# Direct gathers for the first eight mixes, block searches moved among the tiles, and a set-by-set order of window gathers on GpSimd

## What was changed

The first eight tiles' mixes are gathered from the table straight into their place, one indirect DMA for a tile, and the others go through DRAM as before. The input load has four parts instead of three. The angles are computed first on VectorE, the searches for the eight blocks of the window move into slots 8 to 15 of the first stage, and their indices are spread in slot 19; the mask computations of ScalarE move into the slots too. In the window stage GpSimd issues one old gather and then the fresh gather of the set three behind.

```diff
+BEHIND = 3
...
+DIRECT = [(0, 1), (1, 2), (2, 4), (4, 8)]
+EARLY = 8
+SPREAD = 19
...
+            sp.dma_start(mix_i, spread_mix).then_inc(s_spm, 16)
...
+            sp.dma_start(xall[:, 0:2, :], xv[:, 0:2, :]).then_inc(s_x[0], 16)
...
-            sp.dma_start(xall[:, 0:NT // 4, :], xv[:, 0:NT // 4, :]).then_inc(s_x[0], 16)
+            sp.dma_start(xall[:, 2:EARLY, :], xv[:, 2:EARLY, :]).then_inc(s_x[1], 16)
             sp.wait_ge(s_mixg[0], 16)
             sp.dma_start(d_w[0], xmix[:, :]).then_inc(s_mixd[0], 16)
             sp.wait_ge(s_mixd[0], 16)
-            sp.dma_start(wc[:, :, :], mixv[0]).then_inc(s_mix[0], 16)
-            sp.wait_ge(s_w23s, 1)
-            sp.dma_start(d_w23.rearrange("s (c d) -> c s d", c=T), wsubj[:, 3]).then_inc(s_w23d, 16)
+            sp.dma_start(wc[:, EARLY:NT, :], mixv[0][:, EARLY:NT, :]).then_inc(s_mix[0], 16)
 
             for k in range(2):
                 sp.wait_ge(s_itemg[k], 16)
                 sp.dma_start(newv[2 * k], items[:, k]).then_inc(s_items, 16)
-            sp.dma_start(xall[:, NT // 4:NT // 2, :], xv[:, NT // 4:NT // 2, :]).then_inc(s_x[1], 16)
-            sp.dma_start(xall[:, NT // 2:NT, :], xv[:, NT // 2:NT, :]).then_inc(s_x[2], 16)
+            sp.dma_start(xall[:, EARLY:NT // 2, :], xv[:, EARLY:NT // 2, :]).then_inc(s_x[2], 16)
+            sp.dma_start(xall[:, NT // 2:NT, :], xv[:, NT // 2:NT, :]).then_inc(s_x[3], 16)
+            sp.wait_ge(s_w23s, 1)
+            sp.dma_start(d_w23.rearrange("s (c d) -> c s d", c=T), wsubj[:, 3]).then_inc(s_w23d, 16)
...
+            def mix_rows(q):
+                for n in range(*DIRECT[q]):
+                    pool.indirect_dma_start(out=wc[:, n, :], out_offset=None, in_=w0.rearrange("n c d -> (n c) d"),
+                                            in_offset=bass.IndirectOffsetOnAxis(ap=mixrow_i[:, n:n + 1], axis=0),
+                                            bounds_check=w0.shape[0] * T - 1, oob_is_err=False).then_inc(s_direct[q], 16)
+
+            def item_blocks(k):
+                pool.indirect_dma_start(out=items[:, k], out_offset=None, in_=blockv,
+                                        in_offset=bass.IndirectOffsetOnAxis(ap=smalli[:, 16 + SPAN + 2 * k:17 + SPAN + 2 * k], axis=0),
+                                        bounds_check=NCACHE - 1, oob_is_err=False).then_inc(s_itemg[k], 16)
+
+            pool.wait_ge(s_mixr, 1)
+            mix_rows(0)
+            mix_rows(1)
+            pool.wait_ge(s_row, 1)
+            pool.indirect_dma_start(out=tab_i, out_offset=None, in_=tables,
+                                    in_offset=bass.IndirectOffsetOnAxis(ap=row_i, axis=0),
+                                    bounds_check=tables.shape[0] - 1, oob_is_err=False).then_inc(s_tab, 16)
+            mix_rows(2)
...
+                if k == EARLY:
+                    pool.wait_ge(s_mix[0], 16)
+                    add_eye(EARLY, NT)
+                    pool.wait_ge(s_eye, len(DIRECT) + 1)
...
-                        pool.wait_ge(s_tidx, 1)
+                        pool.wait_ge(s_tok, 1)
...
+            def first_mix(q):
+                a, b = DIRECT[q]
+                pool.wait_ge(s_direct[q], 16 * (b - a))
+                add_eye(a, b)
+
             pool.wait_ge(s_cst, 16)
-            pool.wait_ge(s_mix[0], 16)
-            add_eye(0, 4)
-            pool.wait_ge(s_eye, 1)
-            expand(wbd[0], wc[:, 0, :], s_wbd)
-            expand(wbd[1], wc[:, 1, :], s_wbd)
-            add_eye(4, NT)
-            pool.wait_ge(s_eye, 2)
+            for q in range(2):
+                first_mix(q)
+                pool.wait_ge(s_eye, q + 1)
+                expand(wbd[q], wc[:, q, :], s_wbd)
+            pool.wait_ge(s_tab, 16)
+            for k in range(2):
+                item_blocks(k)
+            mix_rows(3)
+            for q in (2, 3):
+                first_mix(q)
+            pool.indirect_dma_start(out=biasg, out_offset=None, in_=bias,
+                                    in_offset=bass.IndirectOffsetOnAxis(ap=sub_i, axis=0),
+                                    bounds_check=SUBJ - 1, oob_is_err=False).then_inc(s_biasg, 16)
+            pool.wait_ge(s_eye, len(DIRECT))
...
-            for n in range(NT):
-                w = RING + 2 * n
-                for k in (w - 2, w - 1):
-                    if RING <= k < NW:
-                        new_rows(k)
-                for k in (w, w + 1):
-                    if k < NW:
-                        old_rows(k)
-                wait(pool, s_l2, n - 1)
-                expand(wbd2[n % 2], mix[:, n, :], s_w23)
+            for w in range(RING, NW + RING):
+                if w < NW:
+                    old_rows(w)
+                if RING <= w - BEHIND < NW:
+                    new_rows(w - BEHIND)
+                n = (w - RING) // 2
+                if (w - RING) % 2 == 1:
+                    wait(pool, s_l2, n - 1)
+                    expand(wbd2[n % 2], mix[:, n, :], s_w23)
...
+            v.tensor_scalar(mixrow_i, mix_i, float(T), const("t"), ALU.mult, ALU.add).then_inc(s_mixr, 1)
...
+            dve.wait_ge(s_gain, 4)
+            dve.wait_ge(s_trig, 3)
+            for m in range(2):
+                ropes_of(m, 0, NT // 4)
...
-            for j in range(SLOTS - 1, -1, -1):
...
+            def found(j):
                 lag(v.scalar_tensor_tensor((chosen, spread[:, 0:B * NI])[j % 2], item_row, blk[:, j:j + 1], last_num,
                                            ALU.is_equal, ALU.mult, accum_out=rep[:, j:j + 1]))
...
+            for j in range(SLOTS - 1, SPAN - 1, -1):
+                found(j)
...
+            def window_rows():
+                dve.wait_ge(s_dve, steps[0])
+                v.tensor_scalar(hit, rep, 0.0, None, ALU.is_gt)
+                link(v.tensor_scalar(miss, rep, 0.0, None, ALU.is_equal))
...
-                    take_indices()
+                    take_tokens()
+                if SPREAD - 11 <= s < SPREAD - 3:
+                    found(s - (SPREAD - 11))
+                if s == SPREAD - 2:
+                    window_rows()
+                if s == SPREAD:
+                    take_windows()
...
-            distance(0)
-            for n in range(5):
-                mask(n)
...
+                if s == 0:
+                    act.wait_ge(s_rowp, 1)
+                    a.copy(item_row, ps[7][:, 0:B * NI]).then_inc(s_row_ready, 1)
...
+                for n in ((2 * s, 2 * s + 1) if s < 4 else (s + 4,)):
+                    if n < NT:
+                        mask(n)
...
+                        pe.wait_ge(s_tok, 1)
+                    if s == SPREAD:
+                        spread_windows()
...
+    spread_mix = np.repeat(a["itok_B_1_198"].reshape(NT, TB).T, T, 0)
```

More of the change, by code:

```diff
@@ L78, in wait, with build @@
         eng.wait_ge(sem, value)
-def build(nc, x, choices, spread_choices, tables, bias, w0, w2, w2t, w3, wqkv, wo, q_scale, k_scale,
+def build(nc, x, choices, spread_choices, spread_mix, tables, bias, w0, w2, w2t, w3, wqkv, wo, q_scale, k_scale,
           cache, consts, out):
@@ L145, in build @@
         cov = pcut(NI * BLOCK // 2).bitcast(BF16)
+        zeros = qt[:, NT // 2 - 1].rearrange("p b h t -> p (b h t)")
         p_tok = pcut(T)
@@ L172, in build @@
         st = [cut(3 * HEADS) for _ in range(2)]
-        zeros = cut(ROW)
         turn = cut(NT * HD // 2).rearrange("p (n d) -> p n d", n=NT)
@@ L198, in build @@
         ft_i = smalli[:, 64:64 + NT]
+        mix_i = smalli[:, 128:128 + NT]
+        mixrow_i = smalli[:, 160:160 + NT]
         st_i = smalli[:, 96:96 + NT]
@@ L219, in build @@
         s_cho, s_spc, s_cst = sem("choices_loaded"), sem("spread_choices_loaded"), sem("consts_loaded")
-        s_x = [sem(f"x_loaded{k}") for k in range(3)]
+        s_x = [sem(f"x_loaded{k}") for k in range(4)]
+        s_spm, s_mixr = sem("spread_mix_loaded"), sem("mix_rows_ready")
+        s_direct = [sem(f"mix_rows_gathered{k}") for k in range(len(DIRECT))]
         s_wqkv, s_wo2, s_scl = sem("qkv_weights_loaded"), sem("out_weights_loaded"), sem("scales_loaded")
@@ L229, in build @@
         s_zero, s_ones, s_pad = sem("zeros_ready"), sem("ones_ready"), sem("pads_cleared")
-        s_pairs, s_cnt, s_cnt2 = sem("item_pairs"), sem("last_counts"), sem("later_counts")
-        s_tokm, s_biasm, s_pwin, s_spread = sem("token_rows_ready"), sem("biases_ready"), sem("window_rows_ready"), sem("indices_spread")
-        s_tidx, s_bnd = sem("indices_ready"), sem("mask_bounds_ready")
+        s_pairs, s_cnt = sem("item_pairs"), sem("item_counts")
+        s_tokm, s_biasm, s_pwin, s_spread, s_spread2 = sem("token_rows_ready"), sem("biases_ready"), sem("window_rows_ready"), sem("token_rows_spread"), sem("window_rows_spread")
+        s_tok, s_tidx, s_bnd = sem("token_indices_ready"), sem("window_indices_ready"), sem("mask_bounds_ready")
         s_trig, s_red, s_gain, s_rope = sem("angles_done"), sem("angles_reduced"), sem("gains_ready"), sem("rope_tables_ready")
@@ L314, in _ @@
         def _(pool):
```

(166 more changed lines are left out.)

8 lines of the change are left out of this document (1 added, 7 removed).

## The computation

```python
x = x + einsum('bct,bcd->bdt', x, w0[itok_B_1_198])              # _L0
# _L1: attention with a paged cache of 257 blocks of 16 rows for each sample
q, k, v = x @ Wq.T, x @ Wk.T, x @ Wv.T                           # 8 query heads, 4 key heads of 32
q, k = rope(rms(q), pos), rope(rms(k), pos)                      # pos = itok_B_37_3939[:, None] + arange(32)
k_blocks = k_blocks.at[blk, :, off, :].set(k)                    # blk = block_tables[pos // 16], off = pos % 16
v_blocks = v_blocks.at[blk, :, off, :].set(v)
k_all, v_all = k_blocks[block_tables], v_blocks[block_tables]
allowed = (kpos <= pos) & (kpos > pos - 128)
p = softmax(where(allowed, q @ k_all.T / 16, -inf))
x = x + (p @ v_all) @ Wo.T
x = x + einsum('bct,bcd->bdt', x, w2[itok_B_0_7])                # _L2
x = x + einsum('bct,bcd->bdt', x, w3[itok_B_0_7]) + fside[itok_B_0_7][:, :, None]   # _L3
```

## The kernel as it stood

| what | value |
|---|---|
| median of 3 runs (lowest to highest) | 456.22 us (452.36 to 459.69) |
| profiled execution, its own time | 456.68 us |
| its span in the profile | 454.9 us |
| busy shares: TensorE, VectorE, ScalarE, GpSimd | 81%, 63%, 55%, 46% |
| mean granted TensorE clock | 0.932 |
| largest share of the chain that ended last | DMA win<-cache,widx, 30% of the span |

### Its profile

How to read it: one execution, slowest core, us unless ns; L and a number is a source line. 1 busy time by engine, 2 the same in 40 slices (tenths; PEclk the granted TensorE clock), 3 DMA queues, 4 the chain that set the end, 5 groups by cost and what they waited for, 6 DMA issues and landing times.

```text
span 454.9 us, 15970 instructions
## 1 busy us (share of the span) xinstructions
PE 367.7 (81%) x6026; PEld 246.9 (54%) x6026; DVE 285.3 (63%) x1021; ACT 248.0 (55%) x912; POOL 208.6 (46%) x239
## 2 busy tenths in 40 slices
PE   1409899999979698897688888788986898888785
PEld 0205466665534476566465566565664665656564
DVE  4870999899990385575455457545664566665473
ACT  3854477777732665564454447544474544744461
POOL 3213556568735454455444455444554554444200
PEclk9999999999999698898988889978998889998699
DMA  7999606012212955556656456654666456656320
GB/s 236 417 350 364 198 35 174 31 46 64 84 55 81 173 127 135 135 140 143 132 122 146 109 124 158 147 128 105 137 159 152 99 138 139 158 145 124 84 60 26
DMA packets 71068, 63.44 MB, mean 139 GB/s; under 512 B 28283, under 2 KB 63147, under 8 KB 70480
## 3 DMA queue, kind: packets, MB, share of 16 engines
q0 software_dynamic: 20608, 31.64, 26.7%
q1 hardware_dynamic: 47600, 27.43, 23.4%
q10 hardware_dynamic: 2784, 3.35, 2.3%
HBM read 58.02 MB, written 15.76 MB: 162 GB/s over the span
## 4 chain that ended last, share of the span: by engine, by line
DMA 36%; issue 13%; PE 10%; POOL 8%; DVE 1%; POOLq 1%; ACT 0%; DVEq 0%
DMA win<-cache,widx 30%; POOL win L351 6%; DMA win<-fresh,widx 5%; PE banks L859 3%; PE banks L875 2%; PE banks L891 2%; POOL win L344 2%; PE banks L840 1%; DVE work L628 1%; PE banks L850 1%; PE banks L884 1%; DMA fresh<-work,toki 1%; POOLq L344 0%; POOLq L351 0%; POOL fresh L373 0%
## 5 line engine op out<-in xcount | busy, mean ns | idle before, releaser
L351 POOL DMA_INDIRECT win<-fresh,widx x64 | 67.6, 1056 | 121.6 <-DMA win<-cache,widx 106.0
L722 ACT ACTIVATE work<-work 128x176 f32<-128x176 f32 x256 | 109.5, 431 | 0.9 <-DVE work L597 0.8
L628 DVE COPY work<-banks 96x1024 f32<-96x1024 f32 x64 | 78.1, 1220 | 37.3 <-PE banks L859 37.2
L714 ACT COPY work<-banks 128x352 f32<-128x352 f32 x64 | 28.7, 449 | 123.2 <-PE banks L840 113.0
L597 DVE CUSTOM_DVE_ANT_0 work<-banks,masks 128x176 f32<-128x176 f32 x256 | 71.3, 334 | 15.0 <-PE banks L850 14.7
L344 POOL DMA_INDIRECT win<-cache,widx x64 | 67.1, 1048 | 26.6 <-issue 19.1
L859 PE MATMUL banks<-cst,work 128*96 128x128 f32 x512 | 78.4, 303 | 0.0
L840 PE MATMUL banks<-cst,win 88*128 88x88 f32 x256 | 33.4, 255 | 38.8 <-DMA win<-fresh,widx 37.9
L859 PEld LDWEIGHTS banks<-cst,work 128*96 128x96 f32 x512 | 61.7, 139 | 4.9 <-issue 2.1
L811 PE MATMUL banks<-wqkv_sb,work 128*128 128x512 f32 x128 | 60.9, 598 | 0.0
L840 PEld LDWEIGHTS banks<-cst,win 88*128 88x128 f32 x256 | 23.7, 146 | 57.2 <-issue 56.1
(11 more groups left out here) (136 smaller groups left out, 506.2 us busy)
## 6 DMA issues: line engine op xcount, KB each, us to landing
work<-win SPq DMA_DIRECT2D x256, 48.0 KB
fresh<-win SPq DMA_DIRECT2D x2, 2048.0 KB, 9.4
out<-work SPq DMA_DIRECT2D x32, 128.0 KB
xall<-x SPq DMA_DIRECT2D x2, 1024.0 KB, 14.1
fresh<-work ACTq DMA_DIRECT2D x1, 2048.0 KB, 27.0
xall<-x SPq DMA_DIRECT2D x1, 2048.0 KB, 19.7
d_w<-xmix SPq DMA_DIRECT2D x2, 512.0 KB, 4.3
win<-cache,widx POOLq DMA_INDIRECT x64, 5.4
```

What stands on the lines that cost most here:

```text
L351: pool.indirect_dma_start(out=win[0:WP, r].rearrange("p o e -> p (o e)"), out_offset=None, in_=partv[1], in_offset=bass.IndirectOffsetOnAx ...
L628: v.tensor_copy(pts[0:PR, (j // GSZ) % 2, j % GSZ].rearrange("p (r k) -> p r k", r=2), pspt[0:PR]).then_inc(s_pc, 1)
L722: e = a.activation(p, p, ACT.Exp, bias=nmax[u % SRING][:, g:g + 1], scale=-1.0, accum_out=rsum[n % 2][:, G * h + g:G * h + g + 1])
```

## Timing with the edit

New time over old: 1.0366, so slower.

The changed kernel took 470.29 us (median of 4 runs, 468.04 to 475.12) where the kernel before, beside it, took 454.29 us: 1.0366 times as long, 95% interval 1.0246 to 1.0485. It is slower by about 16 us.

What follows compares the result with a forecast made beforehand. The prediction took GpSimd's gather loop, waiting for old gathers to land, to bound the window stage, with TensorE and VectorE next. From 456 us it took 45 us (window stage) and 8 us (first stage): 403 us, between 384 and 426.

Steps and rivals of the forecast that it cites:

- What bounds the window stage: Window stage: GpSimd's own loop sets the pace, standing still until the last old gather lands; tile periods about 10 us.
- so GpSimd no longer sets the pace: Window stage: with the fresh gather three sets behind, old rows should have landed; TensorE with VectorE is the next limit.
- the expected 45 us: Window stage: some 28 of 32 tiles are paced by gathers and save 1.6 us each, 45 us less.
- The strongest way to a slower end: Eight-set ring keeps the window stage at 301 us, first-stage slots lengthen by 12 us: 468 us; slower given 0.03.
- Tile time of TensorE and VectorE: 7.8 us: Window stage: 6.96 us seen for an unheld tile, taken as 7.8 us with the last mix and some DMA waiting.
- First stage: 8 us less was expected: First stage: starts about 20 us sooner, but DMA load and moved searches leave little at the end; 8 us less.

## Afterwards

### Why the prediction was wrong

The prediction was 403 us, faster with a chance of 0.92. The kernel became slower, 470.29 us against 454.29 us, ratio 1.0366. Two causes carry this. In the window stage, the new order of gathers closed a ring of waits that held GpSimd 107.0 us for buffers in place of 97.9 us for landings; in the first stage, four small gathers were put behind two large ones, and the last scatter of new rows came 9.95 us later. With only the new window order put into the kernel before, the ratio was 1.0197 (1.0105 to 1.0288); with only the new first stage, it was 1.0157 (1.0032 to 1.0283); the product is 1.036. The intervals do not say which part is larger.

- **What bounds the window stage was read rightly.** The prediction said that GpSimd stood still for the last old gather to land, and that a fresh gather three sets behind would not wait for it. (An old gather brings a set's rows from the cache, a fresh gather the new rows over them.) That wait went from 97.9 us between 170 and 420 us to nothing.
- **The step that failed: "so GpSimd no longer sets the pace".** In the same stretch GpSimd then waited 107.0 us in front of old gathers, for the moves of the values to another layout, which SyncE issues and which free a buffer. GpSimd issues its gathers in the order of the program, so the fresh gather behind went out late as well, though it had no wait for its own old rows: 19.9 us after its old gather in the turn read, where an old gather's median landing was 5.4 us in the kernel before. A ring was closed: last mix of a tile, store of its output, values' moves, old gather, fresh gather, keys, last mix. Two turns that follow each other in the trace take 21.8 and 18.5 us and let two tiles through each, 9 to 11 us a tile, no better than the old order's 10. So the expected 45 us were turned into this wait and not lost to full DMA engines: with the fresh gather two sets behind instead of three, one number changed, these engines moved more (161 GB/s between 170 and 230 us in place of 126), the wait fell to 51.7 us and the kernel took 426.05 us (ratio 0.946). Its traced window stage took 271.9 us, against 316.8 us in the changed kernel and 312.9 us in the kernel before: 41 us less than before, near the 45 forecast. With the output's store put one tile later in SyncE's queue and nothing else changed, the wait fell to 25.2 us and the kernel took 433.68 us (0.9508).
- **The strongest way to a slower end was named** (the ring of eight sets stays the limit because the late fresh gather delays the moves, and searches and masks lengthen the first stage's slots by 12 us; 468 us). Its window half is what happened, but a slower end was given 0.03; that its 468 us lie near 470.29 us is in part luck, since the first stage lost its time mainly elsewhere. The turn had not been laid out: the prediction's sum has no term for the eight moves of a tile, and they took SyncE 5.3 to 6.2 us to issue, with 3.1 to 6.5 us more until a landing in the chain.
- **Tile time of TensorE and VectorE: 7.8 us.** This was of about the right size where nothing held the tiles: such a tile took 7.3 us in the changed kernel, and with two sets behind the period was about 7.6 us around 300 us. The traced stage as a whole, in which waits remain, ran at 271.9 / 32 = 8.5 us a tile.
- **First stage: 8 us less was expected, 10 us more came** (last scatter at 148.10 instead of 138.15 us). The prediction saw that the other loads would eat the early start, but not that the change put two gathers of 2 MB ahead of four small ones on the queue and made GpSimd wait for the small ones before the third tile. With the four small gathers put first, the last scatter came at 136.74 us and the ratio fell from 1.0366 to 1.0153. So that order is the main cause. The work moved into the slots, left as it was there, cost less but not nothing: from the first scatter to the sixteenth it took 40.47 us in the kernel before, 44.48 us in the changed kernel and still 43.50 us with the small gathers first. The Trainium skill, "DMA: Bandwidth & Descriptors", section "Issuing engines are not separate DMA queues", says that transfers run on the same 16 DMA engines whoever starts them; the trace shows these engines 89% busy in the first 45 us, but no run here sets the transfers of one engine against those of another.
- **Left open:** a single trace does not size a cost of 2%. The window stage with the old order took 312.9 us in the trace of the kernel before and 300.6 us in that of the changed kernel with the old order put back, so the two parts rest on the timed ratios. The ratio of 1.0153 with the first stage mended, its last scatter 1.4 us ahead of the kernel before, is a second measure of the window order alone and fits 1.0197. Why two sets behind still leaves 51.7 us of waits for the moves was not tried further, nor were both ways of opening the ring tried together.

### What to carry to other kernels

Before a wait is taken away from an in-order queue, write down the next wait of that queue and what it closes: here buffer, move, gather, product, store. Divide the turn of that ring by the tiles that it lets through, and compare it with the engines' time for a tile; here a use three sets behind let two tiles through a turn where, by the order of the program, a use two sets behind lets three pass. The fall to 426.05 us fits that, but no turn of three tiles was read from a trace. A small transfer that an early stage waits for belongs ahead of the large ones that are needed later.

### What the runs showed of the hardware

Four mix gathers, issued from 19.34 to 25.62 us behind two gathers of 2 MB, were waited for until 36.89 us; issued ahead of the two, from 16.11 to 22.41 us, the last of them was used at 25.31 us without a wait, and the median landing of all eight mix gathers fell from 9.4 to 5.6 us.

The issue of eight 48 KB moves on SyncE took 5.3 to 6.2 us between 284 and 335 us, about 0.6 us a move. The section "Issuing engines are not separate DMA queues" of the Trainium skill's "DMA: Bandwidth & Descriptors" calls the time to initiate a DMA usually small beside the DMA itself. For one move the trace agrees, with 0.6 us against 3.1 to 6.5 us until a landing in the chain; but eight issues in a row on one queue add up to as much as the landing, and they stand on the ring.

The granted clock of TensorE did not decide these times. Between 170 and 230 us its mean was 0.94 in the changed kernel, 1.00 (the higher level, 2.4 GHz, throughout) with the fresh gather two sets behind and 0.91 with the store one tile later, and both were faster. Two executions with the fresh gather two sets behind took 425.57 and 425.96 us at mean clocks of 0.976 and 0.944. In the first 45 us it was 0.77 in the changed kernel and 1.00 with the old window order put back, and the last scatter came at 148.10 and 148.13 us.
